# Edge softmax of a graph layer: destination rows from a row-per-scan-row array, both segment masks from ScalarE

### What does this kernel compute?

```python
alpha = jnp.where(alpha >= 0, alpha, 0.2 * alpha)
amax = jax.ops.segment_max(alpha, dst, num_segments=n)
ex = jnp.exp(alpha - amax[dst])
denom = jax.ops.segment_sum(ex, dst, num_segments=n)
attn = ex / jnp.maximum(denom[dst], 1e-10)
out = jax.ops.segment_sum(h_src * attn[..., None], dst, num_segments=n)
```

### What was edited?

The destination rows are read from an input array of 128 rows, prepared on the host, in seven transfers. The mask `tail` is made by ScalarE as `di * 2^100 - last * 2^100` (0 inside the last segment, hugely negative before it), the mask `head` as `first * 2^100 - di * 2^100`, in seven pieces after the scans; GpSimd does nothing in the stage. VectorE scales the two biases and saves two columns of `pen` in `edge` before `head` overwrites them.

```diff
-                for c in range(CH):
-                    sp.dma_start(di[c * H:(c + 1) * H, j * PIECE:j * PIECE + n],
-                                 t["dst_ext"][0:1, c * CE + j * PIECE:c * CE + j * PIECE + n].broadcast_to([H, n])
-                                 ).then_inc(dst_in[j], 16)
+                sp.dma_start(di[:, j * PIECE:j * PIECE + n], t["dst_ext"][:, j * PIECE:j * PIECE + n]).then_inc(dst_in[j], 16)
...
-        @block.gpsimd
-        def _(pool):
-
-            pool.wait_ge(flat_s, 2)
-            pool.wait_ge(turned, PAIRS)
-            nc.gpsimd.tensor_scalar(tail[:, :], di[:, 1:CE + 1], firstf[:, 1:2], -BIG, ALU.is_lt, ALU.mult
-                                    ).then_inc(tail_s, 1)
...
             run(act, PAIRS, 2, there)
+            act.wait_ge(flat_s, 4)
+            nc.scalar.activation(tail[:, :], di[:, 1:CE + 1], ACT.Identity, bias=firstf[:, 1:2], scale=FAR).then_inc(tail_s, 1)
+            act.wait_ge(rows_s, 4)
+            for j in range(NPC):
+                nc.scalar.activation(pen[:, j * PIECE:(j + 1) * PIECE], di[:, 1 + j * PIECE:1 + (j + 1) * PIECE], ACT.Identity,
+                                     bias=firstf[:, 0:1], scale=-FAR).then_inc(head_s, 1)
...
             nc.vector.tensor_copy(firstf[:, 1:2], di[:, CE:CE + 1]).then_inc(flat_s, 1)
+            dve.wait_ge(flat_s, 2)
+            link(nc.vector.tensor_scalar(whole[:, :], firstf[:, 0:1], firstf[:, 1:2], -BIG, ALU.not_equal, ALU.mult))
+            nc.vector.tensor_scalar(firstf[:, 0:1], firstf[:, 0:1], FAR, None, ALU.mult).then_inc(flat_s, 1)
+            nc.vector.tensor_scalar(firstf[:, 1:2], firstf[:, 1:2], -FAR, None, ALU.mult).then_inc(flat_s, 1)
             link(nc.vector.tensor_tensor(pen[:, 0:CE + 1], di[:, 0:CE + 1], di[:, 1:CE + 2], ALU.not_equal))
             link(nc.vector.tensor_scalar(pen[:, 0:CE + 1], pen[:, 0:CE + 1], -BIG, None, ALU.mult))
-            dve.wait_ge(flat_s, 2)
-            link(nc.vector.tensor_scalar(whole[:, :], firstf[:, 0:1], firstf[:, 1:2], -BIG, ALU.not_equal, ALU.mult))
...
             nc.vector.tensor_tensor(ends[:, 3:4], whole[:, :], pen[:, CE:CE + 1], ALU.min).then_inc(rows_s, 1)
+            nc.vector.tensor_copy(edge[:, 0:1], pen[:, 0:1])
+            nc.vector.tensor_copy(edge[:, 1:2], pen[:, CE:CE + 1]).then_inc(rows_s, 1)
...
-            link(nc.vector.tensor_scalar(head, di[:, 1:CE + 1], firstf[:, 0:1], -BIG, ALU.not_equal, ALU.mult))
             dve.wait_ge(tail_s, 1)
             for j in range(NPC):
+                dve.wait_ge(head_s, j + 1)
...
-        "dst_ext": np.pad(row(dst), ((0, 0), (1, 1)), constant_values=-1),
+        "dst_ext": np.repeat(np.lib.stride_tricks.sliding_window_view(np.pad(dst, (1, 1), constant_values=-1), CE + 2)[::CE], H, 0),
```

More of the change, by code:

```diff
@@ L43 @@
 BIG = 1.0e30
+FAR = 2.0 ** 100
 XP = 8
@@ L1102, in edge_softmax @@
         whole = f.sb("whole", [P, 1])
+        edge = f.sb("edge", [P, 2])
         srow = f.sb("srow", [1, 2, P])
@@ L1111, in edge_softmax @@
         dst_in = f.sems("dst_in", NPC)
-        (slot_s, turned, got, pen_s, tail_s, flat_s, link_s, rows_s, row_ps, crow_s, carry_ps, diff_s, exp_s, back_s, kept_s) = (
-            f.sem(s) for s in ("slot", "turned", "got", "pen", "tail", "flat", "link", "rows", "row_ps", "crow", "carry_ps",
+        (slot_s, head_s, turned, got, pen_s, tail_s, flat_s, link_s, rows_s, row_ps, crow_s, carry_ps, diff_s, exp_s, back_s, kept_s) = (
+            f.sem(s) for s in ("slot", "head", "turned", "got", "pen", "tail", "flat", "link", "rows", "row_ps", "crow", "carry_ps",
                                "diff", "exp", "back", "kept"))
@@ L1123, in _ @@
                 n = PIECE + (2 if j == NPC - 1 else 0)
-                for c in range(CH):
-                    sp.dma_start(di[c * H:(c + 1) * H, j * PIECE:j * PIECE + n],
-                                 t["dst_ext"][0:1, c * CE + j * PIECE:c * CE + j * PIECE + n].broadcast_to([H, n])
-                                 ).then_inc(dst_in[j], 16)
+                sp.dma_start(di[:, j * PIECE:j * PIECE + n], t["dst_ext"][:, j * PIECE:j * PIECE + n]).then_inc(dst_in[j], 16)
             for j in range(NPC):
-                sp.wait_ge(dst_in[j], 16 * CH)
-        @block.gpsimd
-        def _(pool):
-            pool.wait_ge(flat_s, 2)
-            pool.wait_ge(turned, PAIRS)
-            nc.gpsimd.tensor_scalar(tail[:, :], di[:, 1:CE + 1], firstf[:, 1:2], -BIG, ALU.is_lt, ALU.mult
-                                    ).then_inc(tail_s, 1)
+                sp.wait_ge(dst_in[j], 16)
         @block.tensor
@@ L1209, in _ @@
             for j in range(NPC):
-                dve.wait_ge(dst_in[j], 16 * CH)
+                dve.wait_ge(dst_in[j], 16)
             nc.vector.tensor_copy(firstf[:, 0:1], di[:, 1:2]).then_inc(flat_s, 1)
             nc.vector.tensor_copy(firstf[:, 1:2], di[:, CE:CE + 1]).then_inc(flat_s, 1)
+            dve.wait_ge(flat_s, 2)
+            link(nc.vector.tensor_scalar(whole[:, :], firstf[:, 0:1], firstf[:, 1:2], -BIG, ALU.not_equal, ALU.mult))
+            nc.vector.tensor_scalar(firstf[:, 0:1], firstf[:, 0:1], FAR, None, ALU.mult).then_inc(flat_s, 1)
+            nc.vector.tensor_scalar(firstf[:, 1:2], firstf[:, 1:2], -FAR, None, ALU.mult).then_inc(flat_s, 1)
             link(nc.vector.tensor_tensor(pen[:, 0:CE + 1], di[:, 0:CE + 1], di[:, 1:CE + 2], ALU.not_equal))
             link(nc.vector.tensor_scalar(pen[:, 0:CE + 1], pen[:, 0:CE + 1], -BIG, None, ALU.mult))
-            dve.wait_ge(flat_s, 2)
-            link(nc.vector.tensor_scalar(whole[:, :], firstf[:, 0:1], firstf[:, 1:2], -BIG, ALU.not_equal, ALU.mult))
             dve.wait_ge(got, PAIRS)
@@ L1235, in _ @@
             dve.wait_ge(carry_ps, 1)
-            link(nc.vector.tensor_tensor(carry[:, 0:1], p_c[:, 0:1], pen[:, 0:1], ALU.add))
-            link(nc.vector.tensor_tensor(carry[:, 1:2], p_c[:, 1:2], pen[:, CE:CE + 1], ALU.add))
+            link(nc.vector.tensor_tensor(carry[:, 0:1], p_c[:, 0:1], edge[:, 0:1], ALU.add))
+            link(nc.vector.tensor_tensor(carry[:, 1:2], p_c[:, 1:2], edge[:, 1:2], ALU.add))
             head = pen[:, 0:CE]
-            link(nc.vector.tensor_scalar(head, di[:, 1:CE + 1], firstf[:, 0:1], -BIG, ALU.not_equal, ALU.mult))
             dve.wait_ge(tail_s, 1)
             for j in range(NPC):
+                dve.wait_ge(head_s, j + 1)
                 w = slice(j * PIECE, (j + 1) * PIECE)
```

### What does the profiler show before the change?

The page is one execution under the profiler, slowest core; times in us unless marked ns, Lnnn a source line. Parts: engine busy times, 40 slices in busy tenths (PEclk is TensorE's granted clock), DMA queues, the critical chain, the costliest instruction groups (busy, mean ns, idle before and its releaser), DMA issues. The chain is left out here.

```text
span 5412.0 us, 95402 instructions
## 1 busy us (share of the span) xinstructions
PE 4493.0 (83%) x17934; PEld 3443.4 (64%) x17934; DVE 3983.1 (74%) x8790; ACT 1379.7 (25%) x3891; POOL 2259.8 (42%) x2668
## 2 busy tenths in 40 slices
PE   4997995777888899999999804888888886699999
PEld 3665784556666666767776602566666665588888
DVE  4665894666677777778777768899999999644544
ACT  2332342222333333333333302000000001222222
POOL 1221785777777777777777040000000004312222
PEclk9998997555555555555555555999999996599999
DMA  5656453888898999999999411766665554311111
GB/s 191 218 196 228 148 159 115 284 286 299 291 300 300 305 307 305 311 306 314 311 311 301 113 28 54 208 202 201 185 183 173 167 160 135 120 35 39 37 37 37
DMA packets 460354, 1068.80 MB, mean 197 GB/s; under 512 B 62289, under 2 KB 256366, under 8 KB 447230
## 3 DMA queue, kind: packets, MB, share of 16 engines
q1 hardware_dynamic: 370910, 644.05, 38.8%
q0 software_dynamic: 89376, 423.99, 22.6%
HBM read 729.41 MB, written 338.40 MB: 197 GB/s over the span
## 5 line engine op out<-in xcount | busy, mean ns | idle before, releaser
L958 POOL DMA_INDIRECT score_hg<-d_h,score_sring x1568 | 1499.2, 956 | 463.8 <-issue 437.1
L1071 PE MATMUL score_p_hd<-score_hw,score_mt 128*128 128x264 f32 x3936 | 1228.6, 463 | 0.0
L1342 PE MATMUL sum_p_o<-sum_x,sum_mm 128*128 128x264 f32 x3936 | 998.2, 397 | 185.8 <-DVE sum_x L1312 146.8
L1071 PEld LDWEIGHTS score_p_hd<-score_hw,score_mt 128*128 128x128 f32 x3936 | 925.6, 320 | 222.5 <-issue 180.5
L1063 PE MATMUL score_p_enc<-score_ew,score_ea 12*128 12x256 f32 x1968 | 778.0, 494 | 295.9 <-DVE score_mt L974 262.1
L1342 PEld LDWEIGHTS sum_p_o<-sum_x,sum_mm 128*128 128x128 f32 x3936 | 709.2, 190 | 474.8 <-issue 377.9
L1063 PEld LDWEIGHTS score_p_enc<-score_ew,score_ea 12*128 12x128 f32 x1968 | 489.2, 307 | 538.8 <-issue 538.8
L1043 ACT ACTIVATE score_rel<-score_p_enc 128x512 f32<-128x512 f32 x984 | 587.7, 597 | 889.0 <-PE score_p_enc L1063 716.8
L1001 DVE TENSOR_TENSOR score_pr<-score_rel,score_p_hd 128x512 f32<-128x512 f32 x984 | 670.4, 681 | 27.4 <-PE score_p_hd L1071 12.7
L1016 DVE TENSOR_REDUCE score_red<-score_pr 128x16 f32<-128x512 f32 x984 | 625.8, 677 | 0.2 <-issue 0.2
L1451 POOL TENSOR_TENSOR acc_acc<-acc_acc,edge_ex 128x256 f32 (+1 forms) x98 | 78.6, 833 | 1310.2 <-DMA edge_ex<-d_x 1310.2
(11 more groups left out here) (215 smaller groups left out, 4710.4 us busy)
## 6 DMA issues: line engine op xcount, KB each, us to landing
d_g<-score_hg POOLq DMA_DIRECT2D x98, 2112.0 KB
sum_hg<-d_g SPq DMA_DIRECT2D x392, 528.0 KB, 3.7
score_hw<-d_hw SPq DMA_DIRECT2D x492, 264.0 KB
score_dstb<-in_dst_row SPq DMA_DIRECT2D x492, 128.0 KB
d_hw<-node_hsp SPq DMA_DIRECT2D x14, 1848.0 KB, 6.4
score_hg<-d_h,score_sring POOLq DMA_INDIRECT x1568
node_x<-in_x SPq DMA_DIRECT2D x16, 896.0 KB, 5.8
d_h<-node_h SPq DMA_DIRECT2D x14, 924.0 KB, 8.7
```

The lines of the kernel that those rows point to most:

```text
L958: nc.gpsimd.indirect_dma_start(hg[:, k, j, :], None, t["d_h"][:, :], bass.IndirectOffsetOnAxis(sring[:, u % 2, j:j + 1], 0)).then_inc(gat[ ...
L1071: last = nc.tensor.matmul(p_hd[:, p, k, 0:CX], mt[:, u, e], hw[:, u, part, :], start=(part == 0), stop=(part == 1))
L1342: last = nc.tensor.matmul(p_o[:, u, 0:CX], mm[:, v, k, :], x[:, v, k, :], start=(k == 0), stop=(k == GT - 1))
```

### How long did it take before?

| | |
|---|---|
| time, median of 3 runs | 5408.05 us |
| time of the profiled execution | 5413.26 us |
| span of the profile | 5412.0 us |
| busy: PE, DVE, ACT, POOL | 83%, 74%, 25%, 42% |
| mean granted TensorE clock | 0.747 |
| softmax stage, first transfer issued to last copy of ScalarE ended | 3078.70 to 3329.5 us |
| last `slot` instruction of VectorE ends | 3113.50 us |
| transfers of `dst_ext` issued | 3078.70 to 3125.8 us |
| DMA, 3120 to 3150 us | 92 GB/s, share 0.52 |

### What was expected?

The prediction took VectorE's chain to bound the stage, with TensorE and ScalarE waiting for it. Its terms, 40.9 + 42.4 + 6.75 - 0.5 = 89.5 us saved, gave 5319 us, range 5303 to 5345.

### What happened to the run time?

New time over old: 0.9837, so faster.

The kernel takes 5319.07 us (median of 4 runs, 5312.15 to 5324.53) against 5406.74 us (4 runs, 5402.97 to 5410.84) before. The ratio is 0.9837, 95% interval 0.982 to 0.9854, so it is 79 to 97 us faster. The profiled execution took 5324.53 us, with a span of 5323.3 us and a mean granted clock of 0.75.

What follows compares the result with a forecast made beforehand.

Steps and rivals of the forecast that it cites:

- The wait for the rows goes whole: Softmax stage start: VectorE's 40.91 us idle until the destination rows land disappears entirely, as VectorE is busy until 3113.5 us.
- The landing: Destination-row load of 6.4 MB: seven transfers estimated to need about 20 to 25 us, from the split stage's load.
- The multiplication stood still for GpSimd's mask, and is 3.3 us long by itself: VectorE's penalty multiplication, 45.68 us, really lasts about 3.3 us; without GpSimd on the same memory it gives back 42.4 us.
- VectorE's head mask goes to ScalarE and is always in time: After the scans: VectorE loses 6.75 us of mask work; ScalarE makes each piece in about 1.6 us, always ready.
- What is added costs 0.5 us.: Softmax stage: four tiny added VectorE instructions cost about 0.5 us.
- TensorE's clock staying at half through the sums, the way to about 6130 us.: Sums after the stage: 998 us of matmuls would double, giving about 6130 us; slower by over 0.2% had chance 0.04.

### Why was the prediction right?

The forecast was 5319 us and the time is 5319.07 us, 79 to 97 us below before by the interval. The main cause is two stalls of VectorE, the engine that carries the softmax stage alone: it no longer waits 40.9 us for the destination rows, and its multiplication of the penalties takes 3.43 us instead of 45.68 because GpSimd no longer makes a mask at that moment. The stage became 89.76 us shorter by the trace (257.80 to 168.04 us, from its first VectorE instruction to the first of the next stage), where 89.5 us were forecast. Point by point:

- **The wait for the rows goes whole** (term: 40.9 us). It did. With the new transfers alone and both masks as before, the wait was gone and the stage 41.0 us shorter. The landing was said to need 20 to 25 us, by an estimate from another load of the kernel; that was too long, it needed about 17 us, at 426 GB/s. Nothing hung on this, as VectorE asks only 35 us after the issue. The timed executions with the transfers alone bear the term out only in part: their median was 30.8 us below before (21 to 38 us by the interval), and why they moved less than the 41.0 us of the trace stays open. The prediction did not say which part of the new load does it. The runs do: with the new array read in 112 transfers of 8 rows the wait was 34.5 us, and with the old one-row array read in seven transfers over all 128 partitions there was none and the stage took 168.03 us. This agrees with the Trainium skill, "DMA: Bandwidth & Descriptors", section "Why a DMA increments its semaphore by 16 and not by 1": a transfer is spread over the largest number of DMA engines up to 16 that divides the slowest dimension of both sides, so 8 rows use 8; here the DMA share was 0.52 with 8 rows a transfer, and 9 tenths or more with 128. That accounts for a factor of two; the rate fell to a quarter, from 426 to 101 GB/s, and the rest is not explained by a run.
- **The multiplication stood still for GpSimd's mask, and is 3.3 us long by itself** (term: 42.4 us). Right. Read from one coincidence, that it ended 3.28 us after the mask did, it could have been chance. With the mask moved to ScalarE alone the multiplication took 3.43 us, the stage lost 42.3 us and the kernel took 5367.8 us (ratio 0.9907 to 0.994); with the transfers changed alone it stayed at 45.68 us. With GpSimd's mask started under the scans the multiplication took 3.43 us and the second scan 67.62 us instead of 26.29, so the stall goes with GpSimd's instruction. Whether ScalarE beside the multiplication would slow it is not shown, as in every run its mask had ended about 2 us before the multiplication began.
- **VectorE's head mask goes to ScalarE and is always in time** (term: 6.75 us). Right: 1.69 us a piece (11.86 us for seven), the first done 4.7 us before VectorE wanted it, and the next is always ahead of VectorE's 6.2 us a piece. This term was not run alone. By the traces 89.76 - 42.3 - 41.0 leaves 6.4 us for it and for what was added; by the median times of the same three kernels 87.7 - 41.7 - 30.8 leaves 15.2 us, so the timed runs do not settle it.
- **What is added costs 0.5 us.** Too much, but harmless: by the trace of the stage it is 40.91 + 42.25 + 6.75 - 89.76 = 0.15 us. A table load of 1.28 us was overlooked: the exponential's table is now loaded behind the last head piece, with VectorE's first difference ready at about 3196.8 us and the first exponential at 3197.40 us. The half microsecond between them vanishes, because ScalarE waits for VectorE at each later piece.
- **TensorE's clock staying at half through the sums, the way to about 6130 us.** It did not come: the clock was half through the stage and was granted at 0.86 in the first 10 us of the sums, 0.80 before, and full then, although the quiet stretch was 90 us shorter. The sums' matmuls took 997.6 us, as against 998.2.

The agreement to a tenth of a microsecond is partly luck: the four runs span 12 us, and against the 5406.74 us measured beside them the kernel moved by 87.7 us, 1.8 less than forecast.

### What carries over to other kernels?

When an instruction of VectorE is much longer than its size suggests and ends a few microseconds after an instruction of GpSimd, suspect that it stood still for GpSimd; what runs on after GpSimd's end is then about its true length (3.28 us here, 3.43 us alone). Here moving the work to ScalarE gave all of the stall back, and moving GpSimd's instruction under two-input scans of VectorE gave nothing. Load 128 partitions in few transfers over all of them, also when the source repeats rows: cut into 112 transfers of 8 partitions the load fell from 426 to 101 GB/s with stored rows, and from about 235 to 92 with repeated ones. Before laying out a larger input on the host, see whether the large transfer shape alone hides the load.

### What did the runs show of the hardware?

- Long instructions of VectorE and GpSimd excluded each other for their whole length, in both directions. With the mask started 0.14 us after a scan, GpSimd's 42.4 us of work took 68.52 us on the page, because it waited for the scan's end, and the next scan took 67.62 us instead of 26.29. This explains a row of the kernel before as well: the mask's 55.46 us are 13 us behind the two-input comparison, which had started 0.19 us earlier, and 42.4 us of work, which is the length by which the multiplication was too long. A busy time of GpSimd on the page can hold much waiting. This agrees with the Trainium skill, "SBUF — State Buffer", section "Who interferes with whom": whoever starts first holds the port pair that both share for the whole instruction, and VectorE needs it for its fast one-input modes and for two inputs from the on-chip memory. A one-column copy of VectorE, started 0.04 us after the mask was free to work, took its usual 0.15 us and was not held.
- ScalarE's mask, reading the same array during VectorE's comparison, changed nothing: 13.22 us, as in the run where ScalarE made no such mask. It had ended before the multiplication and the scans began, so their lengths (3.43 and 26.29 us) say nothing on this.
- With the seven large transfers, reading each source row eight times moved about 235 GB/s, reading eight stored copies 426 GB/s, with the DMA share at 9 tenths or more in both.
- The time outside the stage differed from run to run by several microseconds, and no run shows why: from the accumulator's memset to the end of the span it was 2071.3 to 2079.9 us in the traces.
